# Softplus maxima read from PSUM inside the sums of a filter pass, and output rows stored by groups

## The chip, the cores and the metric

One NeuronCore of a Trainium2 chip runs the whole kernel as one launch. The metric is the device time of that launch in microseconds (us). Three runs of the kernel before took 6081.84, 6095.48 and 6107.93 us; the median is 6095.48.

## The reference, cut to what matters

A network of four graph layers over 6250 nodes and 100,000 edges (sorted by destination), each with 128 features. Before each layer the nodes are normalised, and each layer's result is added to x. The change touches the third and the fourth layer.

```
def ssp(x):
    return jax.nn.softplus(x) - LOG2

# layer 3 (filter layer)
hn = linear(h, W_node, b_node)
ef = ssp(linear(e, W_e1, b_e1))
ef = ssp(linear(ef, W_e2, b_e2))
m = hn[src] * ef
agg = jax.ops.segment_sum(m, dst, num_segments=N)
out = linear(ssp(linear(agg, W_fc1, b_fc1)), W_fc2, b_fc2)

# layer 4
agg = jax.ops.segment_sum(x[src], dst, num_segments=x.shape[0])
h = jnp.maximum((x + agg) @ W1 + b1, 0.0)
return h @ W2 + b2
```

The kernel computes softplus(z) as max(z, 0) + ln(1 + exp(-|z|)). The second summand is called the low part here, the first the top.

## The kernel before, in words

Edges are taken in chunks of 8 tiles of 128 edges (1024 edges); there are 98 chunks. Each layer has an edge pass: GpSimd (POOL) gathers the rows of the source nodes with one indirect DMA for each tile of 128 edges (`gather_chunk`, recorded at L698), 8 for each chunk, into a ring of four row buffers, and TensorE (PE) sums messages into a window of 128 nodes by a product with a one-hot matrix. POOL waits at the start of each chunk for `rows_free` of its ring buffer, and so may be four chunks ahead of the engine that frees it. The indices of four chunks are copied in one go (L709). The program has a second form for graphs whose destinations are spread wide; these inputs take the narrow form.

The filter pass (`filter_edges`, L990) does, for each chunk: an edge load of 512 KB by the SP queue (L1031, released when PE has used the buffer); PE's first product z1 (L1052) into PSUM; ScalarE (ACT) Abs, Exp and Ln (L1086, L1088, L1090) into low1; VectorE (DVE) the top (L1126, from PSUM, with the bias) and the sum (L1130) into filt1; PE the second product z2 (L1063), which adds onto a bias written by a product of constants (L1058; the float32 bias is split into three bf16 parts in the set-up); ACT the same three functions into low2; DVE the top of z2 (L1136, from PSUM), the sum (L1142), and the message (L1146), which takes off ln 2 and multiplies with the gathered rows; PE the sums (L1073), behind a product that clears the bank (L692); DVE the addition to the accumulator (L1157). DVE also makes the one-hot matrix (L821).

The order on each engine is written out by hand as slots of a skewed loop (`skewed`, L610): each turn i runs a list of steps, each on chunk i plus an offset. For PE it is the second product of i, the first product of i + 2, the sums of i - 1. For ACT it is the low part of z1 of i + 1, the low part of z2 of i. For DVE:

```
walk(v, wide, [(-1, to_messages), (1, first_filter), (0, second_top), (-2, add), (0, make)],
```

z1 and z2 have one PSUM buffer each. z1 is freed after the top of L1126, which waits for Abs only; z2 after the top of L1136. low1, low2, filt1, message and the one-hots have two buffers each. The row buffer is freed after the message.

```
v.wait_ge(low1_chain, 2 * at.n + 1)
v.tensor_scalar(top1[:], z1[:], b1[:], 0.0, ALU.add, ALU.max).then_inc(top1_ready, 1)
v.wait_ge(top1_ready, at.n + 1)
v.sem_inc(z1_free, 1)
```

The last phases are the edge pass of layer 4 (`sum_edges`, L935; it only gathers and sums) and `perceptron_output` (L2059). The latter runs over 13 groups of 512 nodes: DVE joins (L2118), PE multiplies (L2084), ACT applies the relu (L2107), PE multiplies again (L2093), and DVE adds the result and the bias to x (`add_to_x`, L1496 and L1497) and counts up `y_free`. Then `keep_nodes` (L1482), a block of its own, stores the whole of x with one DMA of 3328 KB (L1489) and waits for it.

Of the kernel before, what the change touches and what calls it, by code (L numbers as in the profile page):

```python
# [7 lines left out]
P = 128  # L16
# [973 lines left out]
def filter_edges(nc, k, m, acc):  # L990

    E = C * P
    SETUP = 14
    with ExitStack() as ctx:
# [14 lines left out]
        low1_chain, low2_chain, top1_ready, top2_ready = (sem(n) for n in ("low1_chain", "low2_chain", "top1_ready", "top2_ready"))  # L1009
# [11 lines left out]
        with nc.Block() as block:  # L1021
# [18 lines left out]
            def _(pe):  # L1040
                pe.wait_ge(start, SETUP)
                pe.sem_inc(z1_ready, 2)

                def path(wide):
# [10 lines left out]
                    def second_product(at):  # L1055
                        pe.wait_ge(z2_free, at.n + 1)
                        for half in range(2):
                            pe.matmul(z2[:, half * 512:(half + 1) * 512], ones_b[:], b2_parts[:].rearrange("p g d -> p (g d)"),  # L1058
                                      start=True, stop=False)
                        pe.wait_ge(filt1_ready, at.n + 1)  # L1060
                        for t in range(C):
                            cols = slice(t * P, (t + 1) * P)
                            ins = pe.matmul(z2[:, cols], filt1[at.b][:, cols], w2[:], start=False, stop=(t % G4 == G4 - 1))  # L1063
                        ins.then_inc(z2_ready, 1)
# [15 lines left out]
            def _(act):  # L1080
# [16 lines left out]
                def second_low(at):  # L1097
                    act.wait_ge(z2_ready, at.n + 1)
                    act.wait_ge(low2_free, at.n + 1)
                    low_part(at, z2, low2[at.b], 0.0, low2_chain, low2_ready)  # L1100
# [3 lines left out]
            def _(v):  # L1104
# [5 lines left out]

                ch.add(v.memset(acc[:], 0.0))
                ch.step(v.memset(b2_sum[:], 0.0))
# [7 lines left out]
                for free, count in ((s.agg_free, 2), (z1_free, 1), (z2_free, 1), (low1_free, 2), (low2_free, 2)):  # L1120
                    v.sem_inc(free, count)

                def path(wide):
                    def first_filter(at):
                        v.wait_ge(low1_chain, 2 * at.n + 1)
                        v.tensor_scalar(top1[:], z1[:], b1[:], 0.0, ALU.add, ALU.max).then_inc(top1_ready, 1)  # L1126
                        v.wait_ge(top1_ready, at.n + 1)
                        v.sem_inc(z1_free, 1)  # L1128
                        v.wait_ge(low1_ready, at.n + 1)
                        v.scalar_tensor_tensor(filt1[at.b][:], low1[at.b][:], -LOG2, top1[:], ALU.add, ALU.add).then_inc(filt1_ready, 1)  # L1130
                        v.wait_ge(filt1_ready, at.n + 1)
                        v.sem_inc(low1_free, 1)

                    def second_top(at):
                        v.wait_ge(low2_chain, 2 * at.n + 1)
                        v.tensor_scalar(top2[:], z2[:], 0.0, None, ALU.max).then_inc(top2_ready, 1)  # L1136
                        v.wait_ge(top2_ready, at.n + 1)
                        v.sem_inc(z2_free, 1)

                    def to_messages(at):  # L1140
                        v.wait_ge(low2_ready, at.n + 1)
                        v.tensor_tensor(top2[:], low2[at.b][:], top2[:], ALU.add).then_inc(soft_ready, 1)  # L1142
                        v.wait_ge(soft_ready, at.n + 1)
                        v.sem_inc(low2_free, 1)
                        v.wait_ge(arrived(s, at), (at.turn + 1) * 16 * C)
                        v.scalar_tensor_tensor(message[at.b][:], top2[:], -LOG2, s.rows[at.r][:].rearrange("p t d -> p (t d)"),  # L1146
                                               ALU.add, ALU.mult).then_inc(message_ready, 1)
                        v.wait_ge(message_ready, at.n + 1)
                        v.sem_inc(s.rows_free[at.r], 1)
# [10 lines left out]
                    walk(v, wide, [(-1, to_messages), (1, first_filter), (0, second_top), (-2, add), (0, make)],  # L1160
# [305 lines left out]
class Node:  # L1466
# [11 lines left out]
    def sem(self, n):  # L1478
        return new_semaphore(self.nc, self.m, self.name + n)


def keep_nodes(nc, k, m, name, x_to):  # L1482

    with ExitStack() as ctx:
        kept = new_semaphore(nc, m, name + "kept")
        with nc.Block() as block:
            @block.sync
            def _(sp):
                sp.dma_start(x_to.rearrange("(n p) d -> p n d", p=P), m.x[:]).then_inc(kept, 16)  # L1489
                sp.wait_ge(kept, 16)  # L1490
# [568 lines left out]
def perceptron_output(nc, k, m, acc):  # L2059

    with ExitStack() as ctx:
# [5 lines left out]
            a.sem(n) for n in ("loaded", "sum_ready", "z_ready", "mid_ready", "chain", "y_ready", "y_free"))  # L2067
        with nc.Block() as block:
# [58 lines left out]
def build(nc, k):  # L2127
# [11 lines left out]
    with ExitStack() as whole:  # L2139
# [130 lines left out]
```

## Time and profile before

| what | value |
|---|---|
| median of 3 runs | 6095.48 us |
| profiled execution, its own time | 6113.79 us |
| its span, first to last instruction | 6112.0 us |
| PE busy | 3559.6 us (58%) |
| VectorE busy | 2144.0 us (35%) |
| ScalarE busy | 1128.0 us (18%) |
| GpSimd busy | 3231.6 us (53%) |
| mean granted TensorE clock | 0.58 |

The span is that of one execution, taken by the hardware profiler; 1.79 us of that execution's time lie beside it. Busy time counts compute instructions, and for GpSimd the indirect DMAs that it issues. Names in the rows leave buffer numbers and prefixes of phases out: `e_z` stands for z1 and z2, `e_low` for low1 and low2, `e_top` for top1 and top2, `m_rows` for the ring of row buffers. A row's "<-" after the idle time names what ended the wait, as the profile infers it from semaphore events. Where it names a tensor of another phase (`e_key`), the semaphore had been used there before.

### The profile page before, as it was taken

The numbers are of one execution on the slowest core, as the hardware profiler recorded it, in microseconds if no ns is written. First come the engines' busy times: TensorE is split into PE (matmuls) and PEld (weight loads), VectorE is DVE, ScalarE is ACT, GpSimd is POOL, SyncE is SP. The second block draws the span as 40 slices with busy tenths as digits, with TensorE's granted clock in tenths as the row PEclk, the third lists the DMA queues.
The fourth block names the chain that finished last, engine by engine and source line by source line (L and its number), as shares of the span: only waits on it lengthen the run. The fifth ranks groups of instructions, "written<-read, shape, count | busy, mean of one in ns | idle before, by whom it ended". The sixth has DMA issues, their size and how long they took to land. (4 is left out here: it accounts for less than half of the span.)

```text
span 6112.0 us, 68395 instructions
## 1 busy us (share of the span) xinstructions
PE 3559.6 (58%) x17818; PEld 3000.9 (49%) x17819; DVE 2144.0 (35%) x5593; ACT 1128.0 (18%) x1604; POOL 3231.6 (53%) x3336
## 2 busy tenths in 40 slices
PE   4556656666567777767767466676676523333334
PEld 2555555555356666666666344444444423322333
DVE  5822222222443333333335354455454500000002
ACT  3000000000120011101126344444454400000001
POOL 1556666665335555555520266666666266666663
PEclk8555555555655555555569576676666655555556
DMA  3411111111422222122110222222222211111111
GB/s 115 142 44 43 43 43 43 42 43 40 123 83 56 57 56 56 53 55 57 54 42 1 78 82 76 76 82 79 76 79 76 61 48 44 46 46 43 46 46 46
DMA packets 257180, 369.44 MB, mean 60 GB/s; under 512 B 57486, under 2 KB 177221, under 8 KB 257093
## 3 DMA queue, kind: packets, MB, share of 16 engines
q0 software_dynamic: 100352, 205.72, 12.1%
q1 hardware_dynamic: 156745, 162.74, 8.9%
q8 instruction: 37, 0.61, 0.0%
q14 instruction: 46, 0.38, 0.0%
HBM read 329.23 MB, written 39.00 MB: 60 GB/s over the span
## 5 line engine op out<-in xcount | busy, mean ns | idle before, releaser
L698 POOL DMA_INDIRECT m_rows<-table,m_idx x3136 | 3074.0, 980 | 1758.0 <-issue 930.2
L922 PE MATMUL e_agg<-e_weights,m_rows 128*128 128x16 f32 x1568 | 459.2, 371 | 407.7 <-DMA table<-m_rows 198.9
L922 PEld LDWEIGHTS e_agg<-e_weights,m_rows 128*128 128x128 f32 x1568 | 425.3, 328 | 462.5 <-issue 462.5
L923 PE MATMUL e_agg<-e_weights,m_ones 128*128 128x32 f32 x1568 | 480.2, 397 | 41.3 <-issue 41.0
L692 PE MATMUL e_agg<-m_zeros 1*128 1x128 bf16 (+2 forms) x392 | 157.6, 402 | 567.4 <-DVEq L965 493.1
L983 PE MATMUL e_agg<-e_onehot,m_rows 128*128 128x16 f32 x1568 | 351.8, 374 | 212.8 <-DMA m_rows<-table,m_idx 193.7
L983 PEld LDWEIGHTS e_agg<-e_onehot,m_rows 128*128 128x128 f32 x1568 | 342.0, 330 | 224.6 <-issue 221.8
L923 PEld LDWEIGHTS e_agg<-e_weights,m_ones 128*128 128x128 f32 x1568 | 429.2, 332 | 21.8 <-issue 21.8
L1300 PE MATMUL e_agg<-e_weights,m_rows 128*128 128x64 f32 x1568 | 349.7, 415 | 95.3 <-DVE e_weights L1417 65.7
L1300 PEld LDWEIGHTS e_agg<-e_weights,m_rows 128*128 128x128 f32 x1568 | 332.0, 322 | 142.6 <-issue 142.6
L963 DVE TENSOR_TENSOR m_acc<-m_acc,e_agg 128x128 f32 x98 | 28.3, 289 | 1040.6 <-remote 860.5
L692 PEld LDWEIGHTS e_agg<-m_zeros 1*128 1x128 bf16 x392 | 38.1, 97 | 713.5 <-DVEq L965 499.7
L1277 PE MATMUL e_x<-e_key,e_rows_T 128*128 x1568 | 374.1, 420 | 21.8 <-DMA e_key<-key_dram 21.7
L1277 PEld LDWEIGHTS e_x<-e_key,e_rows_T 128*128 128x128 f32 x1568 | 352.3, 330 | 29.7 <-issue 27.6
L709 POOL COPY m_idx<-m_src_idx 128x32 int32 (+2 forms) x100 | 22.3, 223 | 647.6 <-POOLq L89 287.2
L1052 PE MATMUL e_z<-e_edge,e_w 128*128 128x512 f32 x392 | 256.9, 784 | 138.0 <-DVEq L1128 94.5
L1073 PE MATMUL e_agg<-e_onehot,e_message 128*128 128x16 f32 x1568 | 244.0, 282 | 157.1 <-issue 153.3
L1073 PEld LDWEIGHTS e_agg<-e_onehot,e_message 128*128 128x128 f32 x1568 | 238.7, 225 | 156.5 <-issue 149.0
L1063 PEld LDWEIGHTS e_z<-e_w,e_filt 128*128 128x128 f32 x1568 | 274.9, 271 | 67.5 <-issue 67.5
L1063 PE MATMUL e_z<-e_w,e_filt 128*128 128x128 f32 x1568 | 300.2, 368 | 12.2 <-issue 12.2
L1136 DVE TENSOR_SCALAR e_top<-e_z 128x1024 f32<-128x1024 f32 x98 | 120.0, 1225 | 483.5 <-ACT e_low L1086 444.4
L2107 ACT ACTIVATE o_mid<-o_z,o_b 128x512 f32<-128x512 f32 x26 | 17.9, 688 | 1185.1 <-PE o_z L2084 1184.7
(261 smaller groups left out, 5100.8 us busy)
## 6 DMA issues: line engine op xcount, KB each, us to landing
m_rows<-table,m_idx POOLq DMA_INDIRECT x3136
e_edge<-edge_T SPq DMA_DIRECT2D x98, 512.0 KB
lu_place<-lo_dram SPq DMA_DIRECT2D x49, 512.0 KB, 3.7
e_key<-key_dram SPq DMA_DIRECT2D x98, 256.0 KB
key_dram<-key_out SPq DMA_DIRECT2D x13, 1024.0 KB
table<-m_rows SPq DMA_DIRECT2D x39, 256.0 KB, 2.3
x_dram<-m_x SPq DMA_DIRECT2D x2, 3328.0 KB, 13.2
m_x<-x_in SPq DMA_DIRECT2D x6, 768.0 KB, 7.3
```

Source lines behind the costliest of these rows:

```text
L692: pe.matmul(bank[:, 0:cols], m.zeros[:], m.zeros[:].unsqueeze(1).to_broadcast([1, cols // P, P]), start=True, stop=False)
L698: pool.indirect_dma_start(rows[:, t, :], None, table, bass.IndirectOffsetOnAxis(ap=idx[:, t:t + 1], axis=0)).then_inc(arrived, 16)
L922: pe.matmul(to[:, 0, cols], s.rows[at.r][:, t, :], both[:, t, 0, :], start=False, stop=False)
L923: ins = pe.matmul(to[:, 1:3, cols], m.ones[:], both[:, t, :, :], start=False, stop=(t == C - 1))
L963: v.tensor_tensor(window, window, agg[at.b][:, 0:CW], ALU.add).then_inc(s.added, 1)
L983: ins = pe.matmul(agg[at.b][:, ds(rel[t], W)], s.rows[at.r][:, t, :], s.onehot[at.b][:, t * W:(t + 1) * W], start=False, stop=(t == C - 1))
L1052: ins = pe.matmul(z1[:, cols], w1[:], edge[at.b][:, cols], start=True, stop=True)
L1063: ins = pe.matmul(z2[:, cols], filt1[at.b][:, cols], w2[:], start=False, stop=(t % G4 == G4 - 1))
L1073: ins = pe.matmul(agg[at.b][:, ds(rel[t], W)], message[at.b][:, t * P:(t + 1) * P], s.onehot[at.b][:, t * W:(t + 1) * W], start=False, sto ...
L1136: v.tensor_scalar(top2[:], z2[:], 0.0, None, ALU.max).then_inc(top2_ready, 1)
L1277: ins = pe.matmul(to[:, q * HEADS * W:(q + 1) * HEADS * W], rows_T[:, t, :], key[at.b][:, :, ds(rel[t], W)], start=True, stop=True)
L1300: ins = pe.matmul(to[:, :, ds(rel[t], W)], s.rows[at.r][:, t, :], part[:, q * HEADS * W:(q + 1) * HEADS * W], start=False, stop=(t == C - 1))
```

## The change

In the filter pass, max(z1 + b1, 0) is written as max(z1, -b1) + b1. The top is taken from PSUM inside the instruction that adds the low part (scalar_tensor_tensor with max and add), for z1 and for z2. What is left over for the first filter, the constant b1 - ln 2 for each feature, is multiplied with W_e2 once, in the set-up, and added to the second bias. The tops' own instructions, their buffers and their semaphores go. z2 gets a second PSUM buffer. z1 is now freed after the filter, z2 after the sum. The DVE loop has four steps instead of five.

In the last phase `keep_nodes` goes. The SP queue stores each group's 256 KB of x inside `perceptron_output`, behind a wait for that group's `y_free`.

The diff, cut to its core:

```diff
@@ filter_edges
-    SETUP = 14
+    SETUP = 15
...
-        top1, top2 = sb("top1", [P, E], F32), sb("top2", [P, E], F32)
+        soft = sb("soft", [P, E], F32)
+        neg_b1, shift1 = sb("neg_b1", [P, 1], F32), sb("shift1", [P, 3], F32)
         z1 = ctx.enter_context(nc.psum_tensor("e2_z1", [P, E], F32))
-        z2 = ctx.enter_context(nc.psum_tensor("e2_z2", [P, E], F32))
+        z2 = [ctx.enter_context(nc.psum_tensor(f"e2_z2_{b}", [P, E], F32)) for b in range(2)]
...
             @block.tensor
             def _(pe):
+                pe.wait_ge(consts, 64)
+                pe.wait_ge(shift_ready, 2)
+                pe.matmul(agg[0][0:3, 0:P], shift1[:], w2[:], start=True, stop=True).then_inc(moved_ready, 1)
                 pe.wait_ge(start, SETUP)
...
@@ set-up on DVE
+                v.tensor_scalar(neg_b1[:], b1[:], -1.0, None, ALU.mult).then_inc(shift_ready, 1)
+                v.tensor_scalar(shift1[:], b1[:].to_broadcast([P, 3]), -LOG2, None, ALU.add).then_inc(shift_ready, 1)
                 ch.add(v.memset(acc[:], 0.0))
+                v.wait_ge(moved_ready, 1)
+                ch.step(v.tensor_tensor(b2[:], b2[:], agg[0][0:3, 0:P], ALU.add))
...
-                for free, count in ((s.agg_free, 2), (z1_free, 1), (z2_free, 1), (low1_free, 2), (low2_free, 2)):
+                for free, count in ((s.agg_free, 2), (z1_free, 1), (z2_free, 2), (low1_free, 2), (low2_free, 2)):
...
                     def first_filter(at):
-                        v.wait_ge(low1_chain, 2 * at.n + 1)
-                        v.tensor_scalar(top1[:], z1[:], b1[:], 0.0, ALU.add, ALU.max).then_inc(top1_ready, 1)
-                        v.wait_ge(top1_ready, at.n + 1)
+                        v.wait_ge(low1_ready, at.n + 1)
+                        v.scalar_tensor_tensor(filt1[at.b][:], z1[:], neg_b1[:], low1[at.b][:], ALU.max, ALU.add).then_inc(filt1_ready, 1)
+                        v.wait_ge(filt1_ready, at.n + 1)
                         v.sem_inc(z1_free, 1)
-                        v.wait_ge(low1_ready, at.n + 1)
-                        v.scalar_tensor_tensor(filt1[at.b][:], low1[at.b][:], -LOG2, top1[:], ALU.add, ALU.add).then_inc(filt1_ready, 1)
-                        v.wait_ge(filt1_ready, at.n + 1)
                         v.sem_inc(low1_free, 1)
-
-                    def second_top(at):
-                        v.wait_ge(low2_chain, 2 * at.n + 1)
-                        v.tensor_scalar(top2[:], z2[:], 0.0, None, ALU.max).then_inc(top2_ready, 1)
-                        v.wait_ge(top2_ready, at.n + 1)
-                        v.sem_inc(z2_free, 1)

                     def to_messages(at):
                         v.wait_ge(low2_ready, at.n + 1)
-                        v.tensor_tensor(top2[:], low2[at.b][:], top2[:], ALU.add).then_inc(soft_ready, 1)
+                        v.scalar_tensor_tensor(soft[:], z2[at.b][:], 0.0, low2[at.b][:], ALU.max, ALU.add).then_inc(soft_ready, 1)
                         v.wait_ge(soft_ready, at.n + 1)
+                        v.sem_inc(z2_free, 1)
                         v.sem_inc(low2_free, 1)
...
-                    walk(v, wide, [(-1, to_messages), (1, first_filter), (0, second_top), (-2, add), (0, make)],
+                    walk(v, wide, [(-1, to_messages), (1, first_filter), (-2, add), (0, make)],
@@ perceptron_output
+                def keep(at):
+                    sp.wait_ge(y_free, at.n + 3)
+                    sp.dma_start(x_to.rearrange("(n p) d -> p n d", p=P)[:, ds(at.n * G4, G4), :],
+                                 m.x[:, ds(at.n * G4, G4), :]).then_inc(kept, 16)
+                skewed(sp, k.NG, Item, [(0, keep)])
+                sp.wait_ge(kept, 16 * k.NG)
@@ build
-            perceptron_output(nc, k, m, acc)
-            keep_nodes(nc, k, m, "k4_", k.dram["out"])
+            perceptron_output(nc, k, m, acc, k.dram["out"])
```

## Rows read from the trace of the kernel before

**Rows 1.** Table by stage, filter pass: busy us (instructions) by engine, clock, DMA.

```profile
3480.00:4840.00 1360.00, 891.10 (x3909) 627.45 (x3908) 679.42 (x712) 637.74 (x620) 846.14 (x808) 0.70 0.27 77
```

**Rows 2.** List of waits, 3500 to 4790 us: total us, times, longest.

```profile
POOL m_rows L698 <- DVEq L1149: 165.8, 16, 11.0
POOL m_idx L709 <- DVEq L1149: 61.7, 6, 11.0
```

**Rows 3.** Timeline around one stop of POOL: start, us, engine, line, instruction.

```profile
3602.03 2.05 PE L1063 MATMUL e_z<-e_w,e_filt 128*128 128x128 f32 x16
...
3621.04 0.94 POOL L698 DMA_INDIRECT m_rows<-table,m_idx  x1 [0.30 <-issue]
3624.81 1.02 ACT L1086 ACTIVATE e_low<-e_z 128x1024 f32<-128x1024 f32 x1 [19.32 <-DMA e_key<-key_dram]
...
3626.95 1.06 ACT L1090 ACTIVATE e_low<-e_low 128x1024 f32<-128x1024 f32 x1
...
3628.97 1.23 DVE L1142 TENSOR_TENSOR e_top<-e_low,e_top 128x1024 f32<-128x1024 f32 x1
...
3630.44 1.23 DVE L1146 SCALAR_TENSOR_TENSOR e_message<-e_top,m_rows 128x1024 f32<-128x1024 f32 x1 [0.24 <-DVE e_top L1142]
...
3632.53 0.94 POOL L698 DMA_INDIRECT m_rows<-table,m_idx  x1 [10.55 <-DVEq L1149]
```

**Rows 4.** Groups of instructions, 3500 to 4790 us: busy us, mean ns, idle before.

```profile
L698 POOL DMA_INDIRECT m_rows<-table,m_idx x756 | 806.2, 1066 | 394.6 <-issue 228.4 <-DVEq L1149 165.8 <-POOL m_idx L709 0.5
...
L1136 DVE TENSOR_SCALAR e_top<-e_z 128x1024 f32<-128x1024 f32 x97 | 118.8, 1225 | 481.6 <-ACT e_low L1086 442.5 <-issue 29.1 <-DVE e_filt L1130 4.1
```

**Rows 5.** Timeline of one chunk of the filter pass: POOL's gathers beside DVE.

```profile
3532.64 0.29 DVE L1157 TENSOR_TENSOR m_acc<-m_acc,e_agg 128x128 f32 x1 [0.97 <-DVE e_top L1136]
3532.67 0.95 POOL L698 DMA_INDIRECT m_rows<-table,m_idx  x1 [0.31 <-issue]
...
3533.37 1.22 DVE L1142 TENSOR_TENSOR e_top<-e_low,e_top 128x1024 f32<-128x1024 f32 x1
...
3533.92 1.49 POOL L698 DMA_INDIRECT m_rows<-table,m_idx  x1 [0.30 <-issue]
...
3534.74 1.23 DVE L1146 SCALAR_TENSOR_TENSOR e_message<-e_top,m_rows 128x1024 f32<-128x1024 f32 x1
...
3535.72 1.06 POOL L698 DMA_INDIRECT m_rows<-table,m_idx  x1 [0.30 <-issue]
3536.20 1.28 DVE L1126 TENSOR_SCALAR e_top<-e_z,e_b 128x1024 f32<-128x1024 f32 x1 [0.24 <-issue]
3537.09 0.94 POOL L698 DMA_INDIRECT m_rows<-table,m_idx  x1 [0.30 <-issue]
...
3537.63 1.23 DVE L1130 SCALAR_TENSOR_TENSOR e_filt<-e_low,e_top 128x1024 f32<-128x1024 f32 x1
3538.34 1.34 POOL L698 DMA_INDIRECT m_rows<-table,m_idx  x1 [0.30 <-issue]
```

**Rows 6.** Gathers and POOL's waits, attention pass (400 to 1500) and sum pass (4900 to 6040).

```profile
L698 POOL DMA_INDIRECT m_rows<-table,m_idx x714 | 676.3, 947 | 324.4 <-issue 214.3 <-DVEq L902 110.1
...
POOL m_rows L698 <- DVEq L902: 110.1, 23, 4.9
POOL m_idx L709 <- DVEq L902: 93.6, 22, 4.4
...
L698 POOL DMA_INDIRECT m_rows<-table,m_idx x781 | 739.5, 947 | 389.0 <-issue 226.9 <-DVEq L966 161.6 <-POOL m_idx L709 0.5
```

**Rows 7.** Tail: DVE's last addition by line, the store, and DMA issues (KB, us to landing).

```profile
L1497 DVE TENSOR_TENSOR m_x<-m_x,o_bias x13: 691/691/693, 6056.1 to 6096.4; 128x512 f32 x8, 128x512 f32<-128x512 f32 x5
...
6097.50 0.40 SPq L1489 DMA_DIRECT2D out<-m_x  x1
...
table<-m_rows SPq DMA_DIRECT2D x39, 256.0 KB, 2.3
...
out<-m_x SPq DMA_DIRECT2D x1, 3328.0 KB, 13.2
```

More of the change, by code:

```diff
@@ L1008, in filter_edges @@
         low1_ready, low2_ready, low1_free, low2_free = (sem(n) for n in ("low1_ready", "low2_ready", "low1_free", "low2_free"))
-        low1_chain, low2_chain, top1_ready, top2_ready = (sem(n) for n in ("low1_chain", "low2_chain", "top1_ready", "top2_ready"))
+        low1_chain, low2_chain, shift_ready, moved_ready = (sem(n) for n in ("low1_chain", "low2_chain", "shift_ready", "moved_ready"))
         filt1_ready, soft_ready, message_ready, onehot_ready = (sem(n) for n in ("filt1_ready", "soft_ready", "message_ready", "onehot_ready"))
@@ L1057, in second_product @@
                         for half in range(2):
-                            pe.matmul(z2[:, half * 512:(half + 1) * 512], ones_b[:], b2_parts[:].rearrange("p g d -> p (g d)"),
+                            pe.matmul(z2[at.b][:, half * 512:(half + 1) * 512], ones_b[:], b2_parts[:].rearrange("p g d -> p (g d)"),
                                       start=True, stop=False)
@@ L1062, in second_product @@
                             cols = slice(t * P, (t + 1) * P)
-                            ins = pe.matmul(z2[:, cols], filt1[at.b][:, cols], w2[:], start=False, stop=(t % G4 == G4 - 1))
+                            ins = pe.matmul(z2[at.b][:, cols], filt1[at.b][:, cols], w2[:], start=False, stop=(t % G4 == G4 - 1))
                         ins.then_inc(z2_ready, 1)
@@ L1099, in second_low @@
                     act.wait_ge(low2_free, at.n + 1)
-                    low_part(at, z2, low2[at.b], 0.0, low2_chain, low2_ready)
+                    low_part(at, z2[at.b], low2[at.b], 0.0, low2_chain, low2_ready)
                 both_paths(act, m, lambda wide: walk(act, wide, [(1, first_low), (0, second_low)]))
@@ L1124, in first_filter @@
                     def first_filter(at):
[L1125 to L1127 removed]
+                        v.wait_ge(low1_ready, at.n + 1)
+                        v.scalar_tensor_tensor(filt1[at.b][:], z1[:], neg_b1[:], low1[at.b][:], ALU.max, ALU.add).then_inc(filt1_ready, 1)
+                        v.wait_ge(filt1_ready, at.n + 1)
                         v.sem_inc(z1_free, 1)
[L1129 to L1131 removed]
                         v.sem_inc(low1_free, 1)
[L1134 to L1138 removed]
                     def to_messages(at):
                         v.wait_ge(low2_ready, at.n + 1)
[L1142 removed]
+                        v.scalar_tensor_tensor(soft[:], z2[at.b][:], 0.0, low2[at.b][:], ALU.max, ALU.add).then_inc(soft_ready, 1)
                         v.wait_ge(soft_ready, at.n + 1)
+                        v.sem_inc(z2_free, 1)
                         v.sem_inc(low2_free, 1)
                         v.wait_ge(arrived(s, at), (at.turn + 1) * 16 * C)
[L1146 removed]
+                        v.scalar_tensor_tensor(message[at.b][:], soft[:], -LOG2, s.rows[at.r][:].rearrange("p t d -> p (t d)"),
                                                ALU.add, ALU.mult).then_inc(message_ready, 1)
@@ L1479, in sem @@
         return new_semaphore(self.nc, self.m, self.name + n)
[L1482 to L1490, printed above, removed]
 def add_to_x(v, m, g, y, bias, ch):
@@ L2056, in _, with perceptron_output @@
                 v.wait_ge(y_taken, NG)
-def perceptron_output(nc, k, m, acc):
+def perceptron_output(nc, k, m, acc, x_to):
     with ExitStack() as ctx:
@@ L2067, in perceptron_output @@
             a.sem(n) for n in ("loaded", "sum_ready", "z_ready", "mid_ready", "chain", "y_ready", "y_free"))
+        kept = a.sem("kept")
         with nc.Block() as block:
```

## The prediction

> **What bounds the kernel now.** Read first the table by stage: the filter pass, which most of the change is in, runs from about 3480 to 4840 us, and in it no engine is busy for more than two thirds of the time [rows 1]. So a wait sets its length, not an engine's work; the reader should look for a wait that comes at regular intervals. The list of waits has it [rows 2]: GpSimd (POOL) stands still for a row buffer 16 + 6 = 22 times, 165.8 + 61.7 = 227.5 us, that is 10.3 us each. The timeline around one of the 22 stops shows how they hang together [rows 3]. TensorE (PE) ends the second product at 3602.03 + 2.05 = 3604.08, but ScalarE (ACT) takes it up at 3624.81 only, 20.7 us later, though it is idle. In between POOL goes on gathering at full pace until 3621.98, where all four row buffers are full; 2.8 us after that ACT starts. Then Abs, Exp and Ln end at 3628.01, VectorE (DVE) adds at 3628.97, multiplies from 3630.44 to 3631.67, and POOL gathers again at 3632.53. The pattern is the same at the other stops: a burst of gathers, 34 on average (784 in some 23 bursts), and a stop of 10.3 us. The pass is as long as its gathers at their pace plus its stops. Busy time of DVE and ACT by itself counts for nothing; only what stretches a gather, what lies in the exit from a stop, and how many stops there are.
>
> What stretches a gather: in the filter pass one takes 1066 ns on average [rows 4], in the sum pass and the attention pass, with the same table width, 947 ns [rows 6]. That is 0.119 us for each of 756, 90 us in all, 0.94 us for each of the 96 chunks in the window. One chunk shows whose doing it is [rows 5]: the gather that begins at 3533.92, while the sum L1142 runs (both its inputs in SBUF), takes 1.49 us; the one at 3535.72 beside the message L1146, 1.06; the one at 3538.34 beside L1130, 1.34; the one at 3537.09, while L1126 reads PSUM, 0.94. Each stretched one ends 0.82 us after the VectorE instruction does. The three stretches are 0.54 + 0.11 + 0.39 = 1.04 us, near the mean of 0.94. The message stretches little now because it follows L1142 by 0.24 us, and the gather held by L1142 covers most of it.
>
> At the tail, one store of 3328 KB is issued after the last addition, at 6097.50, and takes 13.2 us to land [rows 7]; the span ends at 6112.0. The profiled execution took 6113.79 us, 1.79 beside its span.
>
> **The change, part by part.**
>
> 1. First filter. Two DVE instructions (1.28 us for L1126, 1.23 for L1130 [rows 5]) become one that reads z1 in PSUM and low1 in SBUF, with a pointer scalar. Its duration is not in the trace; the nearest rows, which read PSUM too, are 1225 ns without a pointer (L1136) and 1.28 us with one (L1126) [rows 4, 5], and I take 1.28. z1 is held until Ln is done instead of Abs; behind it TensorE's first product of the chunk after next is queued. DVE reaches this instruction only after the message, and by then the first Ln is done or about to be, so I cost the hold at nothing; without that cover it would be one Exp and one Ln, 2.1 us.
>
> 2. Second filter. L1136 and L1142 (1.225 and 1.22 us) become one instruction, and z2 gets a second buffer, so that TensorE no longer waits for the maximum. In the busy time, nothing (DVE is not the limit). In the exit from a stop: DVE today spends the time behind Abs on the maximum, then on adding a window and on a one-hot, and so starts L1142 at 3628.97, 0.96 us after Ln ended at 3628.01 [rows 3]. After the change these two come before the wait, and the addition can start with Ln's end. I take 0.9 us for each of 22 stops: **-20 us**. Bounds: 0 (if the addition of the window itself waits for the late result of TensorE) and -22.
>
> 3. Gathers. Of three VectorE instructions per chunk with both inputs in SBUF one is left, the message. If an input from PSUM frees POOL, two stretches go. The row nearest to the new instructions is L1157, two tensors, one of them from PSUM: it is only 0.29 us long, and the gather that begins beside it, at 3532.67, takes 0.95 [rows 5]. L1126 and L1136, which read PSUM alone, hold none either. The message that is left no longer stands behind another holder, so its stretch rises from 0.11 to about that of a first one, 0.39 to 0.54; I take 0.45. Saved per chunk 0.94 - 0.45 = 0.49 us, times 98: **-48 us**. Bounds: 0 (the new instructions hold POOL as before) and 98 x (0.94 - 0.11) = -81.
> The Trainium skill, page "SBUF — State Buffer", section "Who interferes with whom", would have it otherwise: it infers that a tensor_tensor takes only the read half of the pair of ports shared with GpSimd, while making descriptors needs the write half. By that the stretches have another cause, this term is 0, and the gain is 48 us smaller, as in rival B below. The row of L1142 speaks against it: 1.49 against 0.947.
>
> 4. Set-up of the pass. Two small DVE instructions, one small product on PE, a wait of DVE for it and an addition; behind DVE's wait stand the splitting of the bias and the start signal for the first edge loads. A memset of 5.6 us runs over the product. Some 1 us later, at a time when POOL fills its first buffers: between 0 and 1.5, I take **+1 us**.
>
> 5. Output. Thirteen stores of 256 KB, each queued on SP behind the signal that its group is done; only stores stand behind those waits. The groups' last additions come 40.3 / 12 = 3.4 us apart, and a transfer of 256 KB lands in 2.3 us [rows 7], so twelve hide under the output phase. What is left at the end is 2.3 instead of 13.2: **-11 us**. Bounds: -8 (0.4 us of issue for each, and a landing of twice the length) and -11.5 (a barrier less).
>
> Sum: -20 - 48 + 1 - 11 = -78 us, 6113.79 - 78 = 6036 for an execution like the profiled one. That one lies 18.3 us above the median of the runs, 6095.48, so for the median I say **6017 us**, 1.3% faster.
>
> **The rivals.**
>
> A, slower: the bursts become shorter. Nothing in the rows says what keeps PE's result from ACT while POOL gathers; they say only that it ends when POOL stops. In the attention pass, where no gather is stretched (947 ns), POOL stops 23 + 22 = 45 times in 714 gathers, every 16 [rows 6]; if it is the stretches that let PE's results through in the filter pass, taking two of three away brings more stops. One costs 10.3 - 0.9 = 9.4 us, so 8 more eat the gain (30 stops, one per 26 gathers). At one per 20, 17 more, +160 us: 6177. Against it: the sum pass, without stretches too, loses 161.6 us in stops over 781 gathers, less than the filter pass does [rows 2, 6].
>
> B, no change to speak of: the late result is set by PE's own instructions, which stay as many, and a faster burst is followed by a longer stop; or the mixed instructions hold POOL as the old ones (then the change doesn't do what part 3 says). Then 11 of the tail and at most 20 of the exit are left: 6065 to 6085, say 6075. The 20.7 us of delay speak for it; for the other side, that POOL's restart follows its stop so regularly.
>
> C, faster still: with z2 doubled, PE has one product more done before the stop, and the bursts grow. In bursts of 48 there are 16 stops, 6 fewer, -57 us: 5960. For it: VectorE's 2.5 us per chunk less. Against it: after a stop PE's three products still follow each other, and none of them shrinks.
>
> **How the numbers follow.** About 0.5%, 30 us, is what a measurement of this kernel can tell from no change. Forecast 0.52 (5985 to 6050), A 0.13, B 0.21, C 0.14. Faster by over 0.5% are the forecast and C, 0.66; within it B, 0.21; slower A, 0.13. The forecast's own range comes from the bounds of part 3; the whole range reaches over C and B, 5920 to 6100, and leaves out A and the far end of C.
>
> **What would show it.** Right: gathers in the filter pass of 1000 ns or less, stretched beside the message alone; some 22 stops of about 9.4 us, with the addition starting right behind Ln; the chain ending with a store of 256 KB some 4 us after the last addition to x. Wrong: a mean gather still at 1066 (part 3); 30 stops or more (A); fewer, longer stops with the same length of the pass (B). What would overturn the whole is a wait of POOL of more than 230 us in the pass.

## The result, and the profile after

The changed kernel took 6165.5 us (median of 10 runs, 6158.5 to 6195.9) against 6085.4 for the kernel before (10 runs, 6060.2 to 6119.7): a ratio of 1.0137, 95% interval 1.0113 to 1.0161. It is 1.4% slower where 1.3% faster was forecast, and outside the range. The profiled execution took 6172.3 us, its span is 6170.2 (6112.0 before). Source lines lie eight lower than before here.

The table by stage, filter pass of the changed kernel (busy us of PE, PE's weight loads, DVE, ACT, POOL):

```profile
3480.00:4840.00 1360.00, 933.67 (x3694) 637.26 (x3694) 406.55 (x472) 592.60 (x569) 742.61 (x789) 0.65 0.26 74
```

Against [rows 1], VectorE is busy 273 us less; some 240 of them are the two instructions taken out per chunk (an estimate: 98 chunks at 1.28 + 1.23 + 1.225 + 1.22 us before, less 1.28 + 1.22 after). The rest is work behind the pass, which the kernel before, whose pass ends at 4767.9, still has in this window; the pass of the changed kernel ends at 4842.0. POOL is busy 104 us less, for the most part because its gathers are shorter. The list of POOL's waits in that stretch answers to [rows 2]:

```profile
POOL m_rows L690 <- DVEq L1141: 391.2, 47, 12.1
```

47 stops of 8.3 us stand where 22 of 10.3 stood. The groups of instructions in that stretch answer to [rows 4]:

```profile
L690 POOL DMA_INDIRECT m_rows<-table,m_idx x765 | 738.2, 965 | 617.6 <-DVEq L1141 391.2 <-issue 226.4
```

```profile
L1126 DVE SCALAR_TENSOR_TENSOR e_filt<-e_z,e_neg_b,e_low 128x1024 f32<-128x1024 f32 x96 | 123.2, 1284 | 169.7 <-issue 117.2 <-ACT e_low L1086 52.5
...
L1133 DVE SCALAR_TENSOR_TENSOR e_soft<-e_z,e_low 128x1024 f32<-128x1024 f32 x94 | 114.9, 1223 | 638.2 <-ACT e_low L1086 586.3 <-issue 49.6
```

The merged instructions last as priced (1.28 and 1.22 us), and a gather is down from 1066 to 965 ns. The timeline around one of the 47 stops answers to [rows 3]:

```profile
3516.66 3.07 PE L1059 MATMUL e_z<-e_w,e_filt 128*128 128x128 f32 x16
...
3528.32 1.31 PE L1054 MATMUL e_z<-e_b_parts,e_ones_b 3*128 3x512 bf16 x2 [1.73 <-issue]
3528.39 0.95 POOL L690 DMA_INDIRECT m_rows<-table,m_idx  x1 [0.30 <-issue]
...
3531.85 2.99 PE L1059 MATMUL e_z<-e_w,e_filt 128*128 128x128 f32 x14 [1.03 <-issue]
...
3531.91 1.02 ACT L1082 ACTIVATE e_low<-e_z 128x1024 f32<-128x1024 f32 x1 [14.35 <-DMA e_key<-key_dram]
...
3535.14 1.22 DVE L1133 SCALAR_TENSOR_TENSOR e_soft<-e_z,e_low 128x1024 f32<-128x1024 f32 x1 [14.30 <-ACT e_low L1086]
...
3538.69 0.94 POOL L690 DMA_INDIRECT m_rows<-table,m_idx  x1 [9.36 <-DVEq L1141]
```

The reader should see three things. The second product ends at 3519.73, but ScalarE takes it up at 3531.91, 12.2 us later and 2.6 us after POOL's last gather (3529.34). What TensorE does next trickles while POOL gathers (the two instructions from 3528.32 take 1.31 us, with idle time around them), and fourteen of the sixteen of its next product are done in one go once POOL stands. And the addition now starts with Ln's end, so POOL is back after 9.36 us instead of 10.55. Between such stops lie sixteen gathers, nearly always, where 24 to 48 lay before.

The trace also holds the moments at which semaphores are counted up, and they tell what ScalarE waited for at this stop. The semaphore of the second product is counted up at 3531.88, 12.15 us after the product's recorded end and 0.02 us before ScalarE starts. Those of the next first product (recorded end 3522.08) and of the sums (3526.59) follow at 3531.94 and 3532.11: three results that ended within 7 us come out within 0.23 us. So it is TensorE's signal that is late, not ScalarE. (The profile models the ends of TensorE's instructions; whether the product itself or only its signal was held is not shown.) Over the whole pass, 48 of 96 second products reach ScalarE more than 2 us after their recorded end, and in 47 of them the semaphore was counted up within 0.1 us of ScalarE's start. In the kernel before it is 34 of 97.

The tail, VectorE's last addition and the stores among the DMA issues, answers to [rows 7]:

```profile
6165.82 0.69 DVE L1478 TENSOR_TENSOR m_x<-m_x,o_bias 128x512 f32<-128x512 f32 x1
```

```profile
out<-m_x SPq DMA_DIRECT2D x13, 256.0 KB, 2.3
```

The span ends 3.7 us after the last addition, 14.9 before.

Where the time went, counted over all 784 gathers of the pass: they are busy 756.2 us instead of 834.9 (-78.7); stops are 391.2 instead of 231.6 (+159.6); gaps between gathers are the same to 2 us. The pass is 1384.6 us instead of 1305.4, +79.2. The tail gives back 11, the other passes and the gaps between them are 10 shorter together, and the span is 58.2 longer.

### The profile page after: what moved, and what is told of

Read it like the earlier page. It is cut to its first block and busy times, and to the rows that moved or that the text cites. A ratio compares the mean times of both kernels' runs of the same rounds, so it can differ in the third digit from the quotient of the medians.

```text
span 6170.2 us, 68151 instructions
## 1 busy us (share of the span) xinstructions
PE 3660.0 (59%) x17820; PEld 3050.6 (49%) x17821; DVE 1906.9 (31%) x5400; ACT 1124.0 (18%) x1604; POOL 3147.1 (51%) x3336
## 5 line engine op out<-in xcount | busy, mean ns | idle before, releaser
L690 POOL DMA_INDIRECT m_rows<-table,m_idx x3136 | 2990.2, 954 | 1975.9 <-issue 926.3
L1059 PE MATMUL e_z<-e_w,e_filt 128*128 128x128 f32 x1568 | 370.2, 395 | 154.8 <-issue 151.8
L1048 PE MATMUL e_z<-e_edge,e_w 128*128 128x512 f32 x392 | 294.8, 894 | 253.0 <-DVEq L1128 231.6
L1059 PEld LDWEIGHTS e_z<-e_w,e_filt 128*128 128x128 f32 x1568 | 316.2, 290 | 243.4 <-issue 243.3
L1133 DVE SCALAR_TENSOR_TENSOR e_soft<-e_z,e_low 128x1024 f32<-128x1024 f32 x98 | 119.8, 1223 | 657.2 <-ACT e_low L1086 605.2
L1048 PEld LDWEIGHTS e_z<-e_edge,e_w 128*128 128x128 f32 x392 | 103.5, 293 | 353.9 <-DVEq L1128 225.2
L1069 PE MATMUL e_agg<-e_onehot,e_message 128*128 128x16 f32 x1568 | 235.2, 291 | 22.9 <-issue 20.7
L1069 PEld LDWEIGHTS e_agg<-e_onehot,e_message 128*128 128x128 f32 x1568 | 224.8, 227 | 28.6 <-issue 20.5
```

The lines of the kernel that those rows point to most:

```text
L690: pool.indirect_dma_start(rows[:, t, :], None, table, bass.IndirectOffsetOnAxis(ap=idx[:, t:t + 1], axis=0)).then_inc(arrived, 16)
L1048: ins = pe.matmul(z1[:, cols], w1[:], edge[at.b][:, cols], start=True, stop=True)
L1059: ins = pe.matmul(z2[at.b][:, cols], filt1[at.b][:, cols], w2[:], start=False, stop=(t % G4 == G4 - 1))
L1069: ins = pe.matmul(agg[at.b][:, ds(rel[t], W)], message[at.b][:, t * P:(t + 1) * P], s.onehot[at.b][:, t * W:(t + 1) * W], start=False, sto ...
L1133: v.scalar_tensor_tensor(soft[:], z2[at.b][:], 0.0, low2[at.b][:], ALU.max, ALU.add).then_inc(soft_ready, 1)
```

## The experiments

Theories. **T1**: what lets TensorE's results through while POOL gathers is a break in POOL's gathering, and a gather stretched by VectorE is such a break; two of three instructions that stretch were taken away. **T2**: z1 held longer, or z2's second buffer, makes the results late. **T3**: TensorE's instructions by their number fill a queue.

The runs fell on several chips, of two levels. On those called A here (the two profiles so far are at that level) the kernel before has medians of 6085 to 6090 us, on those called B of 5989 to 5994. Ratios are to the kernel before on the same chip. Times in the expectations mostly count from the 6085 us of level A, so on a chip B their ratios are what to compare: 6085 to 6130 us is 1.000 to 1.007, 6165 to 6220 is 1.013 to 1.022. The changed kernel itself was not run on a chip B without another edit; the nearest there is run 4. Stops and passes are counted in one profiled execution each. A stop is an idle time of POOL of over 3 us between two gathers of the filter pass, and the pass runs from its first gather to the end of its last.

**1. Which instruction does it (chip B).** One more VectorE instruction per chunk, behind the merged first filter and ahead of z1's release; the first kernel's reads SBUF twice, the second's, the control, reads PSUM. (In the edits shown here, declarations of tiles and semaphores are left out.)

```diff
+ v.tensor_tensor(extra[:], m.hT[:, 0:E], m.hT[:, E:2 * E], ALU.add).then_inc(extra_done, 1)
+ v.wait_ge(extra_done, at.n + 1)
```
```diff
+ v.tensor_scalar(extra[:], z1[:], 0.0, None, ALU.max).then_inc(extra_done, 1)
+ v.wait_ge(extra_done, at.n + 1)
```

> The changed kernel with one more VectorE instruction per chunk in the filter pass, a tensor_tensor of 128x1024 with both inputs in SBUF into a scratch tile that nothing reads, between the merged first filter and its release of z1. T1 (VectorE instructions that stretch POOL's gathers are what lets TensorE's results through): bursts grow again, 22 to 32 stops in the filter pass instead of 46, gathers at 1.0 us or more on average there, and 6085 to 6130 us although work was added. T2 (the cause is the order: z1 and z2 held or buffered otherwise): 46 stops as in the changed kernel, and 6165 to 6220. T3 (TensorE's own instructions fill a queue): 46 stops, 6165 to 6220.

> Control to the run with one more SBUF instruction: at the same place a tensor_scalar of 128x1024 that reads z1 in PSUM and writes the same scratch tile, of about the same length (1.25 us). T1: it stretches no gather, so 46 stops stay and the time is 6165 to 6220. If instead it is VectorE's time by itself that sets the number of stops (anything that keeps VectorE longer at a chunk): the same as the run with the SBUF instruction, under 6130.

Measured: 6051.3 us, 1.0098 (1.0079 to 1.0118), 24 stops; the control 6146.8, 1.0248 (1.0224 to 1.0272), 46 stops. The stops came as T1 said; both ratios lie 0.003 above the upper ends of its times. POOL's gathers between 3500 and 4600 us, the first kernel and then the control:

```profile
L690 POOL DMA_INDIRECT m_rows<-table,m_idx x675 | 714.1, 1058 | 356.5 <-issue 206.3 <-DVEq L1144 148.8 <-POOL m_idx L701 1.5
```

```profile
L690 POOL DMA_INDIRECT m_rows<-table,m_idx x613 | 590.1, 963 | 374.2 <-DVEq L1144 188.4 <-issue 185.8
...
L701 POOL COPY m_idx<-m_src_idx 128x32 int32 x19 | 4.0, 209 | 132.1 <-DVEq L1144 132.1
```

Two instructions of the same length (1228 and 1225 ns) at the same place: the one that stretches gathers (1058 ns) makes the kernel 95 us faster than the one that doesn't (963 ns). VectorE's time by itself is not the cause. The Trainium skill, page "SBUF — State Buffer", section "Who interferes with whom", infers that a tensor_tensor takes only the read half of the ports shared with GpSimd and so leaves descriptor writing alone. By that the added tensor_tensor would not stretch a gather, but here the gathers took 95 ns more on average than in the control. Whether it holds up the writing of descriptors or the reading of the gather's indices, which lie in SBUF, is not shown.

**2. Half of the change, and one z2 (chip B).** First, the second filter as before (with z2's two buffers); then the first filter as before (the constant that the set-up adds to the second bias goes with it); then the whole change with one z2:

```diff
- v.scalar_tensor_tensor(soft[:], z2[at.b][:], 0.0, low2[at.b][:], ALU.max, ALU.add).then_inc(soft_ready, 1)
...
+ v.tensor_scalar(top2[:], z2[at.b][:], 0.0, None, ALU.max).then_inc(top2_ready, 1)
...
+ v.tensor_tensor(soft[:], low2[at.b][:], top2[:], ALU.add).then_inc(soft_ready, 1)
```
```diff
- v.scalar_tensor_tensor(filt1[at.b][:], z1[:], neg_b1[:], low1[at.b][:], ALU.max, ALU.add).then_inc(filt1_ready, 1)
...
+ v.tensor_scalar(top1[:], z1[:], b1[:], 0.0, ALU.add, ALU.max).then_inc(top1_ready, 1)
...
+ v.scalar_tensor_tensor(filt1[at.b][:], low1[at.b][:], -LOG2, top1[:], ALU.add, ALU.add).then_inc(filt1_ready, 1)
```
```diff
- z2 = [ctx.enter_context(nc.psum_tensor(f"e2_z2_{b}", [P, E], F32)) for b in range(2)]
+ z2 = [ctx.enter_context(nc.psum_tensor(f"e2_z2_{b}", [P, E], F32)) for b in range(1)]
```

> First filter merged as in the changed kernel; second filter as before (maximum of z2 into SBUF, then a tensor_tensor of two SBUF tiles), z2's two buffers kept. T1: the stretch beside the SBUF sum is back, so 24 to 36 stops and 6080 to 6130. T2 (z2's second buffer or its later release): about 46 stops, 6150 or more.

> First filter as before (maximum of z1 into SBUF, then the sum of two SBUF tiles; z1 released after Abs), second filter merged with z2's two buffers. T1: one of the two stretches is back, 24 to 40 stops and 6080 to 6140. T2 with z1's hold as the cause: near the kernel before less its tail, 6075; T2 with z2's buffer as the cause: 46 stops and 6150 or more.

> The changed kernel with one buffer for z2 instead of two. T1: no gather is stretched, so 46 stops stay; the time is that of the changed kernel or more, since the second product now waits for the sum that reads z2. T2 (the second buffer lets TensorE run ahead and makes its results late): stops fall to 22 to 30 and the time to 6030 to 6090.

Measured: second filter as before 6111.1 us, 1.0199 (1.018 to 1.0219), 34 stops, gathers 0.994 us on average. Its stops lie at the weak end of T1's numbers, but its time does not fit them: 1.0199 is no better than the change (1.0138 in run 4), since the stops are fewer but longer, 9.1 us against 7.2, and the stretches cost. First filter as before: 1.0048 (1.0032 to 1.0063), 21 stops, gathers 1.051 us, z2's two buffers kept. One z2: 1.0213 (1.019 to 1.0235), 47 stops. T2 falls for z2: with the second buffer 21 stops can be had, without it 47 stay. Restoring the first filter also undoes z1's longer hold, so that run alone would not part T1 from T2; the added SBUF instruction, where z1 is held as long as in the change or longer, does.

The one-z2 run also answers a rival, TensorE's granted clock, which is lower in the changed kernel (0.64 between 3500 and 4600 us, 0.69 before). Here it is 0.72, with 47 stops; in the run of the old filters with two pauses (number 7) it is 0.67, with none:

```profile
3500.00:4600.00 1100.00, 630.54 (x3050) 451.70 (x3050) 338.96 (x392) 488.32 (x469) 625.48 (x648) 0.72 0.27 75
```

```profile
3500.00:4600.00 1100.00, 789.86 (x3226) 534.86 (x3225) 553.45 (x579) 526.32 (x497) 809.91 (x835) 0.67 0.28 78
```

**3. The last part alone (chip B).** The kernel before with the stores by groups:

```diff
-             keep_nodes(nc, k, m, "k4_", k.dram["out"])
+                 skewed(sp, k.NG, Item, [(0, keep)])
```

> The kernel before with the change's last part alone: the output rows stored by groups inside the last phase. Expected from the tail of the changed kernel (3.7 us behind the last addition against 14.9): 11 us less than before, a ratio of 0.998, the filter pass as before with some 22 stops. If the stores disturbed the output phase: no gain, ratio 1.000 or more.

Measured: 5984.4 us, 0.9982 (0.9966 to 0.9999): 9 us less by the medians, near the 11 expected, with an interval from 1 to 20. Its filter pass is 1218.6 us with 16 stops, which is the one trace of the old filters' pass at level B.

**4. The sum pass (chip B).** The changed kernel with the same SBUF tensor_tensor per chunk, in the last sum pass instead:

```diff
+ v.tensor_tensor(extra[:], m.hT[:, 0:C * P], m.hT[:, C * P:2 * C * P], ALU.add).then_inc(extra_done, 1)
+ v.wait_ge(extra_done, at.n + 1)
  onehot_of(v, m, s, at.chunk, at.w, at.b)[1].then_inc(onehot_ready, 1)
```

> The changed kernel with one tensor_tensor of 128x1024, both inputs in SBUF, per chunk of the last sum pass, where VectorE has little to do; its result goes to a scratch tile that nothing reads. The filter pass stays as in the changed kernel. T1: gathers of the sum pass stretched to about 1.0 us on average (some 40 us more), and in return fewer than its 24 stops, 16 or under, so the pass (1136.8 us in the changed kernel) comes out between 1100 and 1150. If the effect is one of the filter pass alone: 24 stops stay, and the pass is 1170 to 1190.

Measured: 1.0138 (1.0117 to 1.0159). In the sum pass the gathers go to 0.999 us and the stops from 25 to 30 (in ten runs on chip B without the addition) to 16, so the effect is not one of the filter pass alone; but the pass takes 1131.9 us, where 1120.7 to 1127.5 are usual: what the stops give back, the stretches cost.

**5. A break without VectorE (chips B and A).** POOL makes its break itself, ahead of the eight gathers of each chunk of the filter pass, in the changed kernel:

```diff
+ pool.memset(s.pause[:], 0.0).then_inc(s.paused, 1)
+ pool.wait_ge(s.paused, turn * RING + (r + 1))
+ pool.sem_inc(s.idx_seen, 1)
  gather_chunk(pool, m.rows[r], m.idx[b][:, r * C:(r + 1) * C], s.gathered[r], table)
```

with a tile of 128x512, of 128x64, of 128x1024; then with 128x512 ahead of every four gathers; then without a memset, by waiting ahead of three chunks in four for the rows of the chunk before:

```diff
+ if s.pausing and r:
+     pool.wait_ge(s.gathered[r - 1], (turn + 1) * (16 * C))
+     pool.sem_inc(s.idx_seen, 1)
  gather_chunk(pool, m.rows[r], m.idx[b][:, r * C:(r + 1) * C], s.gathered[r], table)
```

> The changed kernel with one POOL instruction more per chunk of the filter pass: a memset of 128x512 ahead of the chunk's eight gathers, and POOL's wait for its end, so that POOL issues no gather for some 0.5 to 1 us in each chunk; no VectorE instruction is added. T1a (it is the break in POOL's issuing that lets TensorE's results through, and a stretched gather is such a break): 20 to 35 stops instead of 46, at a price of 50 to 100 us of memsets; 6060 to 6140 in all. T1b (the break must come within a gather, while VectorE holds POOL): 46 stops stay and the memsets come on top, 6200 to 6270.

> As the run with POOL's pause (changed kernel, a memset and a wait for its end ahead of the eight gathers of each chunk of the filter pass), with a memset of 128x64 instead of 128x512: about 0.15 us instead of 0.54, the wait as before; 40 us less of memsets in all. If the break itself is what counts, however short: 7 to 12 stops, the filter pass 1150 to 1180 us (1189.8 with the longer pause), 5915 to 5950 in all. If TensorE's results need the length of the break to get through: 20 or more stops and 1220 us or more for the pass.

> The changed kernel with a longer POOL pause in each chunk of the filter pass: memset of 128x1024 (about 1.05 us; 0.54 with 128x512, 0.16 with 128x64) and the wait for its end. If the break per chunk sets the number of stops: none or one or two are left, and the pass is 784 x (0.99 + 0.30) + 98 x 1.6 = 1168 us or a few more, 20 to 40 us under the kernel before with its pause (1201.8), because the two stretches are gone: the merged filters then earn what part 3 of the prediction gave them. On the slower chip 5920 to 5945, on the faster one 5900 to 5930. If 15 stops stay as with 128x512, the pass is 1290 or more, 6060 in all.

> The changed kernel with two POOL pauses per chunk of the filter pass, each a memset of 128x512 with the wait for its end, one ahead of every four gathers. As the run with the long pause in total break (2 x 1.1 against 1.6 us), but no single break is longer than in the run with one pause of 128x512. If the total counts: no stops, the pass near 1168 + 98 x 0.6 = 1225. If a single break has to have a length: 7 to 15 stops as with one such pause, and 1300 or more.

> The changed kernel, where POOL makes its break without an instruction of its own: ahead of the gathers of three chunks in four of the filter pass it waits until the rows of the chunk before have landed. If the break in issuing is what counts: 0 to 20 stops instead of 46, the pass 1160 to 1300. If it takes a POOL instruction that uses SBUF's port (a memset, or a gather held by VectorE): 40 stops or more and a pass over 1400.

Measured: 128x512 on chip B 5954.8 us, 0.9938 (0.9915 to 0.9962), 7 stops, better than expected; 128x64 on chip A 6172.9, 1.0123 (1.0081 to 1.0165), 41 stops, so the break needs a length per chunk; 128x1024 on chip B 5943.1, 0.9919 (0.989 to 0.9947), none; two of 128x512 on chip B 5944.2, 0.9924 (0.9902 to 0.9946), none; by waiting, chip B, 5949.8, 0.9929 (0.9892 to 0.9966), 11 stops. It takes no particular instruction: waiting does it too. And two breaks do as well as one long one. The run with the long pause failed in its time: the pass was to be 1168 us or a few more and 20 to 40 us under the old filters with one pause (1201.8); it took 1210.9, with gathers of 1.048 us. Whether it is the gaps as such that count, or POOL's lower rate of issue, these runs don't part.

POOL between 3500 and 4600 us with two pauses per chunk, and ScalarE's waits for z there, first in the changed kernel, then with the pauses:

```profile
L690 POOL DMA_INDIRECT m_rows<-table,m_idx x714 | 682.1, 955 | 318.6 <-issue 316.2 <-POOL e_pause L762 2.4
L762 POOL MEMSET e_pause<- 128x512 f32 x179 | 96.6, 539 | 0.1
```

```profile
ACT e_low L1082 <- DMA e_key<-key_dram: 515.1, 38, 16.0
ACT e_low L1082 <- PE e_z L1048: 80.4, 37, 2.3
```

```profile
ACT e_low L1089 <- PE e_z L1055: 259.0, 51, 7.7
ACT e_low L1089 <- PE e_z L1066: 227.9, 80, 5.1
ACT e_low L1089 <- issue: 27.8, 13, 5.6
ACT e_low L1089 <- DMA e_key<-key_dram: 2.2, 1, 2.2
```

The wait put down to a DMA of keys, which has nothing to do with z, is the mark of the late result: TensorE had long been done, so the profile found another releaser. It falls from 515.1 us to 2.2. What is left is waiting for TensorE proper, and there a result is taken at once: none of the second products reaches ScalarE more than 2 us after its end. The timeline with two pauses, for a first product:

```profile
4003.31 3.78 PE L1055 MATMUL e_z<-e_edge,e_w 128*128 128x512 f32 x4 [5.50 <-DVEq L1135]
...
4007.21 1.11 ACT L1089 ACTIVATE e_low<-e_z,e_b 128x1024 f32<-128x1024 f32 x1 [5.62 <-PE e_z L1055]
```

0.12 us from the product's end at 4007.09 to Abs.

With one pause of 128x512 the results are still late, though only 7 stops are left. The same wait there:

```profile
ACT e_low L1087 <- DMA e_key<-key_dram: 421.6, 53, 21.4
```

53 of 97 second products reach ScalarE over 2 us late in that run, but only 6 of them in a stop of POOL. So a pause need not bring every result at once: it is enough that a result comes out before the ring of row buffers is full.

**6. All passes (chip A).** The changed kernel with run 5's pause in every pass that gathers in order:

```diff
+ s.pause, s.paused = sb("pause", [P, 128 if name == "e1_" else 512], F32), sem("paused")
```

The shorter tile is in the softmax pass (`e1_`, which ends at 3083 us); the expectation names the attention pass for it by mistake.

> The changed kernel with POOL's pause ahead of each chunk in all four passes that gather in this order (memset of 128x512; of 128x128 in the attention pass). T1a as a rule of the chip and not of the filter pass: stops fall from 46 to 15 or fewer in the attention pass, from some 72 to 30 or fewer in the pass that ends near 3070, from some 27 to 12 or fewer in the last sum pass; each pause costs 1.1 us per chunk, some 105 us a pass, so the attention pass gains 50 to 100, the pass that ends near 3070 100 to 200, the last sum pass 0 to 30: 5650 to 5800 in all. If the other passes wait for something else: their stops stay and they get longer by 50 to 105 us each, 6100 or more.

Measured: 6010.4 us, 0.9859 (0.9817 to 0.99). The expectation of 5650 to 5800 failed. In the last sum pass stops fell from 24 to 10 as expected, but at the price of the pauses (1134.7 us against 1136.4). In the attention pass 39 of 48 stops stayed and the pass grew by 23 us, to 1246.6; in the softmax pass, with the short pause, 61 of 73 stayed, and it lost 26 (1301.5 against 1327.5). What these two passes wait for besides isn't settled. The gain is the filter pass's.

**7. What the merged filters are worth without stops (chip A).** The old filters, with stores by groups, with one pause of 128x512 per chunk; and old and merged filters with two:

```diff
  halves = (slice(0, C // 2), slice(C // 2, C))
  for n, part in enumerate(halves):
+     pool.memset(s.pause[:], 0.0).then_inc(s.paused, 1)
+     pool.wait_ge(s.paused, turn * (2 * RING) + (2 * r + n + 1))
```

> The filter pass of the kernel before, with the change's stores by groups, and with POOL's pause of 128x512 per chunk: the rest of the change (merged maxima, z2's second buffer) is absent. If TensorE's late results were all that the change lost by, the merged filters are worth their two removed stretches once the pause is there: 0.49 us for each of 98 chunks, 48 us, so this kernel is 30 to 60 us slower than the changed one with the same pause (5954.8), 5985 to 6015. If the merged filters are worth nothing even then: 5945 to 5965.

> The filter pass of the kernel before (maxima and sums apart, one z2), with the stores by groups and with two POOL pauses of 128x512 per chunk, as the changed kernel had in the run without any stop (1207.1 us for the pass, gathers of 0.958 us). With no stops in either, what is left between the two is what the merged filters take off the gathers: if they are worth what part 3 of the prediction gave them, this pass is 1207 + 40 to 90 us, gathers near 1.05, and the kernel 40 to 90 us slower than its partner in this call. If the stretch hides in the pauses: 0 to 15 us.

> The partner on the same chip: the changed kernel with two POOL pauses of 128x512 per chunk, as run before: no stops, the pass 1200 to 1215 us, gathers at 0.96, and 40 to 90 us less in all than the kernel with the old filters and the same pauses, if part 3 holds; within 15 us of it if not.

Measured: old filters, one pause 5965.3 us, 0.9792 (0.9754 to 0.983), no stop, pass 1201.8; old filters, two pauses 6081.3, 0.9986 (0.9973 to 0.9999), no stop, gathers 1.100, pass 1319.3; merged, two pauses 5972.8, 0.9808 (0.9792 to 0.9825), no stop, gathers 0.957, pass 1206.5. The old filters with two pauses differ from the pausing changed kernel by the filter part of the change alone (merged filters, z2's second buffer, set-up). With equal pauses and no stops that part takes 112.8 us off the pass, more than expected. But the old filters need one pause only, and then they are level with the merged ones, where they were expected 30 to 60 us slower than the changed kernel with the same pause. With one pause on the same chip, the merged filters' pass is the longer one: 1241.0 us with 15 stops (run 6) against 1201.8 with none.

**All of it in one table.** The break per chunk is worked out as (pass - stops - 974.2) / 98, where 974.2 us is the sum pass of the changed kernel without its stops, 1136.8 - 162.6 for as many gathers: it holds stretches and pauses alike.

```
filter pass of                        chip   pass     stops (us)   break per chunk, us
change + PSUM instruction              B    1397.7   46 (416.1)    0.08
change (run with sum pass altered)     B    1308.1   44 (315.8)    0.18
change                                 A    1384.6   47 (391.2)    0.20
change, one z2                         B    1365.4   47 (363.0)    0.29
second filter as before                B    1336.2   34 (310.8)    0.52
change + pause 128x64                  A    1408.8   41 (374.3)    0.62
first filter as before                 B    1277.1   21 (214.5)    0.90
before                                 A    1305.4   22 (231.6)    1.02
before (run with new stores)           B    1218.6   16 (137.1)    1.09
change + SBUF instruction              B    1279.7   24 (197.8)    1.10
change + pause 128x512 (all passes)    A    1241.0   15 (128.5)    1.41
change + pause 128x512                 B    1189.8    7  (63.3)    1.55
change + waits                         B    1189.3   11  (42.3)    1.76
before + pause 128x512                 A    1201.8    0            2.32
change + two pauses                    A    1206.5    0            2.37
change + two pauses                    B    1207.1    0            2.38
change + pause 128x1024                B    1210.9    0            2.42
before + two pauses                    A    1319.3    0            3.52
```

The number of stops follows the break per chunk, whoever makes it, in the large: some 45 below 0.3 us, 16 to 24 around 1, 7 to 15 from 1.4 to 1.8 and none from 2.3 on. It is no exact law: 41 stops stand at 0.62 and 34 at 0.52. Beyond 2.3 a break costs its own length. The shortest passes lie between, near 1190.

T3 was not tried by changing the number of TensorE's instructions; but results come at once with the same instructions when POOL breaks twice per chunk, so their number alone is not it. That TensorE's signals come late is in the trace (the stop at 3531.9). Which path in the chip POOL's issuing keeps busy, and whether TensorE's instruction supply is held too, no run here tells.

## Why the prediction was wrong

Part 1, the merged first filter: the 1.28 us taken was right.

Part 2: the exit was shortened as said: in the stop shown the addition starts 0.03 us after Ln's end (3535.11) instead of 0.96. Its term is 0.9 for each of "22 stops", and this is **the step that failed**: the count was carried over from the kernel before, in this part and in the sum. The count was not a constant of the pass but itself a result of the stretches: the run showed 47 stops in place of 22, and 159.6 us more in stops where the sum had 20 less.

Part 3: right in direction and undersized. Gathers lost 78.7 us, near the bound of 81 rather than the 48 taken: between 3600 and 4500 us, 26 of 507 gathers last over 1.1 us, where it was 136 of 539. The message's stretch did grow as said, to 0.36 us on average where it stretched a gather at all (the gathers of over 0.98 us that end some 0.82 us behind a message), but there were 40 such gathers for 98 chunks: 47 messages ran in a stop, with no gather beside them. The prediction counted the stretches as loss alone; each was also the break in which TensorE's results got through.

Part 4: TensorE's first product starts 16.7 us after the pass's first gather instead of 15.6, about the 1 us taken. Part 5: -11.2 in the trace, as predicted, and -9 by the medians as a run by itself.

Rival A, at 0.13, is what happened in its mechanism: fewer stretches, more stops. Its price is near (47 stops of 8.3 us, one per 17 gathers, against "one per 20" at 9.4). That its time, 6177, is near the median of 6165.5 is in part luck: the stops cost 20 us more than it says, and the gathers saved 31 more. It was set aside because the sum pass, without stretches, loses only 161.6 us. That row didn't weigh against it: it too stops less when its gathers are stretched (run 4). The attention pass with its stops every 16 gathers [rows 6] was the nearer row, and the filter pass now has just that pattern.

Rival B's fewer and longer stops don't show (they are more and shorter), nor do rival C's fewer stops by z2's second buffer: with one z2 or two there are 44 to 47. (The second buffer is worth something in time: the pass takes 1365.4 us with one and 1308.1 with two, on the same chip.)

## What to carry to other kernels

When work is taken off an engine that hinders another, ask who used the hindrance: here the stretched gathers acted as breaks in POOL's issuing, and TensorE's results got through in them. A number of stalls read from a profile is a result, not a constant; price a change by what sets it. Where results arrive late only while POOL issues gathers without a break, a break of POOL's own per chunk can be worth more than the work saved: with one pause of 128x512 or 128x1024, two of 128x512 or waits, the kernel took 0.979 to 0.994 of its time before. Too short a break (128x64) left it at 1.0123, and two where one was enough (the old filters) at 0.9986.

## What was not expected of the hardware

- While POOL issued indirect DMAs without a break, a TensorE result reached ScalarE 12.2 us after its recorded end (20.7 us in [rows 3]); with 2.4 us of break per chunk one took 0.12 us.
- A memset of 128x512 f32 on POOL took 539 ns, and one per chunk left 7 stops where 44 were (chip B); one of 128x64, 158 ns, left 41 of 47 (chip A).
- The kernel before is some 1.5% faster on some chips than on others (medians of 5989 to 5994 and of 6085 to 6090 us). In one trace of its filter pass at each level, the faster one has 16 stops and 1218.6 us, the slower 22 and 1305.4.
